# Graph attention on one core: first queries projected sooner, first scores issued before the values, 24 identity transposes at the start

**Trace summary.** How to read it: one execution, slowest core, us unless ns; L and a number is a source line. 1 busy time by engine, 2 the same in 40 slices (tenths; PEclk the granted TensorE clock), 3 DMA queues, 4 the chain that set the end, 5 groups by cost and what they waited for, 6 DMA issues and landing times. The chain is left out here.

```text
span 1125.2 us, 25089 instructions
## 1 busy us (share of the span) xinstructions
PE 1092.7 (97%) x9344; PEld 791.2 (70%) x9344; DVE 1024.2 (91%) x1786; ACT 1016.2 (90%) x1812; POOL 426.2 (38%) x355
## 2 busy tenths in 40 slices
PE   6799999999999999999999999999999999999997
PEld 5467777777767677777677777677777777766664
DVE  4789999999999999999999999999999999989995
ACT  3799999999889999999999999999999999889994
POOL 2022244442244432444422444433344441344433
PEclk9899999999999999999999999999999999999999
DMA  8997699777986689876898758996689776975444
GB/s 260 284 288 211 205 303 289 237 236 248 268 300 225 198 272 311 272 232 196 275 340 269 216 194 293 290 298 207 196 310 287 248 225 214 289 227 154 137 125 104
DMA packets 156999, 273.77 MB, mean 243 GB/s; under 512 B 16080, under 2 KB 90320, under 8 KB 156880
## 3 DMA queue, kind: packets, MB, share of 16 engines
q1 hardware_dynamic: 156880, 272.17, 77.3%
HBM read 122.16 MB, written 78.64 MB: 178 GB/s over the span
## 5 line engine op out<-in xcount | busy, mean ns | idle before, releaser
L875 DVE CUSTOM_DVE_ANT_0 neg_logits<-score,adj_log 128x1024 f32<-128x1024 f32 x512 | 617.0, 1211 | 51.9 <-PE score L577 50.6
L756 ACT ACTIVATE neg_logits<-neg_logits,neg_max 128x1024 f32<-128x1024 f32 x512 | 592.7, 1158 | 48.2 <-DVE neg_max L875 43.2
L606 PEld LDWEIGHTS ring<-ident,neg_logits 128*128 128x128 f32 x3072 | 357.8, 140 | 133.4 <-issue 74.3
L606 PE MATMUL ring<-ident,neg_logits 128*128 128x128 f32 x3072 | 450.0, 276 | 1.0 <-ACT probs_T L810 0.9
L810 ACT COPY probs_T<-ring 128x512 f32<-128x512 f32 x576 | 319.0, 584 | 29.3 <-PE ring L606 27.9
L1011 POOL TENSOR_SCALAR adj_log<-adj_log 128x1024 f32<-128x1024 f32 x64 | 177.7, 2777 | 354.3 <-DMA adj_log<-adj 354.3
L577 PE MATMUL score<-k_stack,q_early 128*128 128x512 f32 x768 | 270.1, 434 | 13.7 <-DMA q_early<-q_parts 5.7
L635 PE MATMUL attn<-probs_T,v_sb 128*32 128x256 f32 x4096 | 273.5, 385 | 0.2
L635 PEld LDWEIGHTS attn<-probs_T,v_sb 128*32 128x32 f32 x4096 | 107.5, 109 | 93.0 <-issue 48.8
L890 DVE STREAM_TRANSPOSE turned_probs<-neg_logits 128x1024 f32<-128x1024 f32 x128 | 158.6, 1239 | 3.8 <-DMA probs_T<-turned_probs 3.8
L1045 POOL COPY inv_wide<-inv_sum 128x256 f32<-128x256 f32 x64 | 25.5, 399 | 320.2 <-DVE inv_sum L897 320.2
(11 more groups left out here) (62 smaller groups left out, 840.1 us busy)
## 6 DMA issues: line engine op xcount, KB each, us to landing
probs_T<-turned_probs SPq DMA_DIRECT2D x512, 128.0 KB, 3.9
adj_log<-adj SPq DMA_DIRECT2D x64, 512.0 KB, 6.0
k_parts<-proj_out SPq DMA_DIRECT2D x56, 512.0 KB, 5.5
q_parts<-proj_out SPq DMA_DIRECT2D x56, 512.0 KB, 5.4
k_stack<-k_parts SPq DMA_DIRECT2D x28, 1024.0 KB, 7.1
q_early<-q_parts SPq DMA_DIRECT2D x32, 512.0 KB, 5.7
x_raw<-xT SPq DMA_DIRECT2D x16, 512.0 KB, 6.4
q_early<-q_parts SPq DMA_DIRECT2D x32, 256.0 KB, 3.0
```

Source lines behind the costliest of these rows:

```text
L606: mm = nc.tensor.transpose(bank[:, k * P:(k + 1) * P], neg_logits[j % LSLOTS][:, kt * P:(kt + 1) * P], ident[:])
L756: nc.scalar.activation(neg_logits[j % LSLOTS][:], neg_logits[j % LSLOTS][:], ACT.Exp, bias=neg_max[j % LSLOTS][:], scale=-1.0, accum_out=r ...
L875: nc.vector.tensor_tensor_reduce(neg_logits[j % LSLOTS][:], score[j % 2][:], adj_log[(QT * g + t) % ADJ_SLOTS][:], -1.0, NEVER, ALU.add, A ...
```

**Old kernel.**

| What | us |
| --- | --- |
| Time, median of 3 (lowest to highest) | 1126.77 (1125.39 to 1127.44) |
| The profiled execution: its time / its span | 1127.01 / 1125.2 |
| TensorE (PE) busy | 1092.7 (97%) |
| VectorE (DVE) busy | 1024.2 (91%) |
| ScalarE (ACT) busy | 1016.2 (90%) |
| GpSimd (POOL) busy | 426.2 (38%) |
| Transfers, mean over the span | 243 GB/s |

**Reference program.**

```python
q = (x @ Wq.T + bq).reshape(b, n, H, DK).transpose(0, 2, 1, 3)   # k and v likewise
logits = jnp.einsum('bhqd,bhkd->bhqk', q, k) / np.sqrt(DK)
logits = logits + jnp.log(jnp.clip(adj, ADJ_MIN, None))[:, None, :, :]
attn = jax.nn.softmax(logits, axis=-1)
out = jnp.einsum('bhqk,bhkd->bhqd', attn, v).transpose(0, 2, 1, 3).reshape(b, n, d)
out = out @ Wo.T + bo
return _layer_norm(x + out, gamma, beta)
```

**Patch.** The order of the eight channel projections becomes key, query, query of the first half, then the rest. At the start 24 transposes of the identity are put into TensorE's list; nobody reads their output. The four value projections move from ahead of the first scores to between them: unit 0's scores, two values, unit 1's scores, two values, unit 2's scores; they now write the banks of the later ring and of `attn`. SP's list is put in another order: the second half of x later, the constants after the first adjacency tile, the queries' stores and loads ahead of most of the key placements, the next graph's x and the second adjacency tile behind three of those placements. VectorE and ScalarE split the next graph's x after the first logits (VectorE: after unit 2's, ScalarE: after unit 1's exponential), where they did it before them.

```diff
-FIRST_ORDER = ((0, 0), (1, 0), (0, 2), (0, 1), (1, 1), (0, 3), (1, 2), (1, 3))
+FIRST_ORDER = ((0, 0), (0, 2), (0, 3), (1, 0), (0, 1), (1, 1), (1, 2), (1, 3))
...
+        first_banks = ring + [attn]
...
             load_weights(0, wkT)
             load_x(x_raw, 0, 0)
-            load_x(x_raw1, 0, 1)
             load_weights(1, wqT)
             sp.dma_start(bk_col[:], bk).then_inc(biases_in, 16)
             sp.dma_start(bq_col[:], bq).then_inc(biases_in, 16)
+            sp.dma_start(bv_row[:], bv.partition_broadcast(P)).then_inc(biases_in, 16)
+            load_x(x_raw1, 0, 1)
             load_weights(2, wvT)
-            sp.dma_start(bv_row[:], bv.partition_broadcast(P)).then_inc(biases_in, 16)
-            for row, vec in ((bo_row, bo), (gamma_row, gamma), (beta_row, beta)):
-                sp.dma_start(row[:], vec.partition_broadcast(P)).then_inc(consts_in, 16)
-            sp.dma_start(wo[:], woT.rearrange("(c p) n -> p c n", p=P)).then_inc(consts_in, 16)
+
+            def load_constants():
+                for row, vec in ((bo_row, bo), (gamma_row, gamma), (beta_row, beta)):
+                    sp.dma_start(row[:], vec.partition_broadcast(P)).then_inc(consts_in, 16)
+                sp.dma_start(wo[:], woT.rearrange("(c p) n -> p c n", p=P)).then_inc(consts_in, 16)
...
-            for n in range(QT):
-                load_adj(n)
-
+            load_adj(0)
+            load_constants()
+            store_first(1, 0, PAIR, first_stored[0])
+            store_first(2, 0, PAIR, first_stored[1])
+            sp.wait_ge(proj_done, 4)
+            place_keys(0)
+            sp.wait_ge(first_stored[0], 16 * 2)
+            load_q_early(0, 0)
+            sp.wait_ge(first_stored[1], 16 * 2)
+            load_q_early(0, 1)
+            sp.wait_ge(proj_done, 6)
+            place_keys(4)
+            place_keys(3)
+            place_keys(5)
             sp.wait_ge(x_lo_ready, 1)
             load_x(x_raw, 1, 0)
-            sp.wait_ge(proj_done, 2)
-            place_keys(0)
-            store_first(2, 0, PAIR, first_stored[0])
-            sp.wait_ge(proj_done, 5)
-            place_keys(4)
-            store_first(5, 0, PAIR, first_stored[1])
-            sp.wait_ge(first_stored[0], 16 * 2)
-            load_q_early(0, 0)
-            place_keys(3)
-            sp.wait_ge(first_stored[1], 16 * 2)
-            load_q_early(0, 1)
-            place_keys(5)
+            load_adj(1)
             place_keys(2)
             place_keys(1)
             load_q_late(0)
             place_keys(7)
             place_keys(6)
...
+            pe.wait_ge(ident_ready, 1)
+            for _ in range(24):
+                nc.tensor.transpose(attn[:, 0:P], ident[:], ident[:])
+
             first_x = ((x_hi, x_lo), (x_hi1, x_lo1))
             for n, (h, o) in enumerate(FIRST_ORDER):
-                if n < HALVES:
+                if h not in [half for half, _ in FIRST_ORDER[:n]]:
                     pe.wait_ge(x_hi_ready, h + 1)
                     pe.wait_ge(x_lo_ready, h + 1)
...
-            for j in range(AHEAD):
-                scores(0, 0, j, True)
+            pe.wait_ge(proj_done, len(FIRST_ORDER))
+            scores(0, 0, 0, True)
+            pe.wait_ge(w_hi_ready, 3)
+            pe.wait_ge(w_lo_ready, 3)
+            first_values(0)
+            first_values(1)
+            scores(0, 0, 1, True)
+            first_values(2)
+            first_values(3)
+            scores(0, 0, 2, True)
...
-            split_x(x_raw, 1, 0)
             log_adjacency(0, 0)
             for j in range(EXP_AHEAD):
                 exponential(0, j)
+            split_x(x_raw, 1, 0)
...
+            logits(0, 0)
+            first_values(0)
+            first_values(1)
+            logits(0, 1)
+            first_values(2)
+            first_values(3)
+            logits(0, 2)
             split_x(x_raw, 1, 0)
-            for j in range(AHEAD):
-                logits(0, j)
```

More of the change, by code:

```diff
@@ L386, in _ @@
             place_keys(6)
+            store_first(1, PAIR, TOK, queries_stored)
             store_first(2, PAIR, TOK, queries_stored)
-            store_first(5, PAIR, TOK, queries_stored)
             store_first(6, 0, TOK, queries_stored)
             store_first(7, 0, TOK, queries_stored)
-            for n in range(QT, ADJ_SLOTS):
-                load_adj(n)
+            load_adj(2)
             sp.wait_ge(queries_stored, 16 * 8)
@@ L543, in _ @@
                 channel_projection(proj[:, n % OUTS, :], *first_x[h], o)
[L544 to L555, removed]
             def scores(g, b, j, first):
@@ L656, in output_projection, with first_values @@
                 mm.then_inc(out_proj_ready, 1)
-            for j in range(AHEAD):
-                scores(0, 0, j, True)
+            def first_values(v):
+                if v < 2:
+                    pe.wait_ge(proj_done, 5 + v)
+                value_projection(first_banks[v][:, :], *first_x[FIRST_VALUES[v][0]], FIRST_VALUES[v][1])
+            pe.wait_ge(proj_done, len(FIRST_ORDER))
[8 more added lines that the diff above has]
+            scores(0, 0, 2, True)
+            pe.wait_ge(ident_ready, 1)
+            pe.wait_ge(consts_in, 16 * 4)
+            pe.wait_ge(proj_done, OUTS * HALVES)
             def attend(g, b, i, has_prev, has_cur, has_next, projecting):
@@ L857, in _, with first_values @@
                 low_part(dst[:, 1, :], dst[:, 0, :], proj[:, n % OUTS, :], n + 1, o)
-            for v, (h, o) in enumerate(FIRST_VALUES):
-                n = len(FIRST_ORDER) + v
+            def first_values(v):
+                h, o = FIRST_VALUES[v]
                 kt = TT * h + 2 * (o - 4)
-                values_out(v_sb[:, :, kt:kt + 2, :].rearrange("p q s d -> p s q d"), proj[:, n % OUTS, :], n + 1)
+                values_out(v_sb[:, :, kt:kt + 2, :].rearrange("p q s d -> p s q d"), first_banks[v][:, :], len(FIRST_ORDER) + v + 1)
             def logits(g, j):
```

**Predicted.** Behind the first 60 us TensorE was taken to be busy almost without a gap, so early gains shift the end: 1.7 us at unit 3's logits plus 0.9 from full clock, about 2.6, giving 1124.2 us, range 1120.8 to 1127.6.

**After the run.** The kernel now needs 0.54% more time.

| What | us |
| --- | --- |
| Before, median of 6 (lowest to highest) | 1126.41 (1124.44 to 1128.48) |
| Changed, median of 6 (lowest to highest) | 1131.62 (1129.68 to 1136.52) |
| Ratio with its 95% interval | 1.0054 (1.0038 to 1.0069) |
| Profiled execution of the changed kernel: its time / its span | 1129.68 / 1127.9 |

The change makes the kernel slower by about 5 us. The profiled execution of the changed kernel is the fastest of its six, and that of before (1127.01) lies above its median, so the two traces differ by only 2.7 us of span.

The account below looks back on a forecast made before the run.

Parts of the forecast that it names:

- the lead of the first units: First 60 us: unit 0's scores some 7 us sooner, mostly given back; about 2.6 us kept to the end.
- The rival: First units: x late, later stores delay pair 0's regrouping, units 1 to 2 us later; 1128.3 us; slower had chance 0.15.
- The stores and the regrouping: Transfer list: later stores push pair 0's regrouping back; with a late x, units start 1 to 2 us later.
- The late x: Next graph's x, its load issued only at about 30 us; VectorE and ScalarE may stand still until about 36.
- Unit 3's logits: Pair 0 on VectorE: expected at about 36.5 us where they were at 38.18, the 1.7 us term.
- The first queries: Query loads before unit 0's scores: issued at about 21 to 23 us, landed by about 26.
- The values: Four value projections, now between the first scores on TensorE: about 5.6 us at full clock.
- the split of x: Next graph's x on VectorE: 1.23 us, moved from ahead of the first logits to behind unit 2's.
- The full clock: TensorE from 36 to 41 us, before at half clock: full clock gives another microsecond, 0.9 in the sum.

**Why the prediction was wrong.**

The prediction was 1124.2 us, from 1120.8 to 1127.6, with 0.15 for slower; measured were 1131.62 us, 0.5% slower than before.

**The main cause: the transfer list ends later, and pair 1 hangs on its end.** One engine issues all transfers in order, and from about 16 to 50 us it issues almost without a pause. The change starts its run of stores and placements at 16.5 us instead of 14.8, since the query projections wait until 12.2 us for their weights, and it moves two loads from the idle start of the list into that run. The late query stores are issued 3.1 us later, the next graph's x 3.8 us later, the regrouping (the transfers of pair 0's turned probabilities) ends 4.7 us later, and pair 1 waits for its queries and its regrouping. In a second trace of the same kernel the larger part was lost earlier, at unit 4, whose scores waited 2.81 us for keys out of the same list. Two runs show that the list does it. Six transfers of 1 KB put into the old kernel's list, with nothing else changed, cost 4.0 us (1129.76 against 1125.77) and brought the same two waits in pair 1. The changed kernel with the two loads back at the start and the queries' weights split first took 1126.14 us, level with before (ratio 1.0006, 0.9996 to 1.0016); its list began at 14.4 us, and its first units came sooner as well. What the runs do not separate is issue time from bytes: in the changed kernel the transfer engines were also almost idle from 12 to 16 us (share 0.02 against 0.83) and full from 41 to 60, so the two loads cost both.

**The step that failed: that the lead of the first units would last.** The prediction summed that lead to 2.6 us, let VectorE and ScalarE keep it from 41 to 60 us, and let it shift the end by as much. In the trace it was gone at unit 5 (44.47 us against 44.30; the terms stand below), and behind 60 us another 2.4 us were lost, for which the sum had nothing. Busy shares do name VectorE for 41 to 60 us (18.59 of 19 us), but at 65 us the limit is another: pair 1's first scores wait 1.02 us for queries that SP issued 2.8 us later than before. The kernel with the loads early and the queries' weights split first shows it too: it is 3.6 us ahead at unit 5 and has only 1.0 us left at pair 1's unit 8, level in the end. The issue times behind 40 us were not worked into the sum, though the late query stores, and the wait for them, stand in the same list as the loads that were.

**The rival was right in the main and had too small a chance.** Named as the way to slower, at 1128.3 us, were an x that lands late and late stores that push the regrouping of pair 0 back, with units 1 to 2 us late. The stores and the regrouping are what was measured, but sized too small (2.6 and 3.9 us at pair 1's unit 8 in two traces). The late x did not hold up the first trace: its split on VectorE followed unit 2's logits at 38.08 us without a wait; in the second, ScalarE waited 1.33 us for it.

**Unit 3's logits: expected at about 36.5 us, measured at 39.78.** Three terms were off. The first queries landed at 26.96 us, not 26. The values were priced at 5.6 us, as in the trace of before (48 matmuls from 21.67 us on, 0.116 us each, granted clock 1.00), but after the change TensorE had stood still for 3.22 us, the granted clock of 27.4 to 33 us was 0.52, and the first 24 of the 48 matmuls took 5.0 us, 0.21 us each, where the other 24 took 2.7 us. And the split of x took 1.78 us and came after them. This step explains why the lead of 6.1 us was gone by unit 3, but not the slower kernel: with the values put back ahead of the scores the time stayed at 1131.61 us, since the scores then waited for keys, 3.17 us at unit 4.

**The full clock came, but what was gained beside it did not always stay.** About 0.9 us was expected from a full clock from 36 to 41 us (the row behind it is that of 33 to 41). The granted clock was 1.00 instead of 0.50 in both stretches, and in the first trace the changed kernel gained 1.4 us from unit 3 (1.60 us late) to unit 5 (0.17 us late). In the second trace the wait for keys took it back: 1.39 us late at unit 3, 2.78 at unit 5. No run changes the clock alone, so how much of the 1.4 us is the clock's is not shown.

**The keys of unit 4 were taken to be in time.** They land 1.36 us too late in one trace of the changed kernel and 2.81 us in another; in the second the granted clock was 0.50 behind that wait (from 42 to 44 us, 1.00 in the first) and unit 5 was 2.8 us late.

**The transposes did not delay the first projection.** They took 4.75 us, 0.20 us each, and ended before the first projection, which began at 7.75 us as before (7.78); the prediction's sum has no term for them. The first projection's matmuls started 0.23 us apart instead of 0.43 and it ended about 1 us sooner, but the next one waited 2.83 us for the queries' weights until 12.20 us, and then its matmuls started 0.43 us apart again until 15.6 us (granted clock 0.50 from 12.3 to 15.6). The record of the granted clock does not show that the transposes changed it: it reads 1.00 from 0 to 12 us in both kernels. No run leaves them out, so what they gain or cost in the whole is not shown.

**What stays open.** The medians lie 5.2 and 6.0 us apart in two series, while the traces account for 2.6 and 3.9 us up to pair 2. The rest comes at later boundaries between graphs, where any trace, that of before too, loses 0 to 2 us; why the changed kernel should lose more there is not settled. Over its 12 timed executions the mean granted clock ran from 0.987 to 0.995, with the lowest values in the slowest ones (1136.52 us at 0.989, 1134.50 us at 0.987), so more time at half clock may be a part of it, but no trace of such an execution was taken.

**What to carry to other kernels.**

Where one engine issues all transfers in order, its list is a resource like TensorE's: follow a change of order through to the last transfer that the next stage waits for, not only to the one that it was made for. In the kernel before, six issues of 1 KB added to a full part of the list moved the next x by 4.2 us and cost 4.0 us of the whole. In the changed kernel two loads of 512 KB, moved from an idle part into the full one, stood there for 1.09 us of issue (0.58 and 0.51); what their bytes cost beside that was not told apart. One placement in the changed kernel took about 0.62 us of issue beside 4.8 us (the median) from issue to landing. In sum these small times still decided, as the six issues of 0.62 us show; whether a second issuing engine would help was not tried.

**What was unexpected of the hardware.**

- Small transfers were not cheap to issue: in the full part of the list a transfer of 1 KB took 0.62 us of SP's time (3.75 us for six), like one of 128 KB there (4.97 us for eight). Meanwhile the transfer engines ran dry: their share fell to 0.07 from 42 to 44 us, where they were full without the six (1.05).
- A faster pace behind the transposes did not last: the first projection's matmuls started 0.23 us apart (0.43 before), TensorE then stood still for 2.83 us, and the next ones started 0.43 us apart from 12.20 to 15.65 us, at a granted clock of 0.50 from 12.3 to 15.6. Before, the first matmuls started 0.43 us apart up to 13.46 us although the granted clock reads 1.00 there.
- The same kernel lost 0.2 us at unit 5 in one trace and 2.8 us in another, by when the keys of one head landed (waits of 1.36 and 2.81 us).
